# Taking unread TensorE matmuls out of the FFN of a two-block vision tower

## The chip, the cores and the metric

One core of a Trainium2 chip runs the whole network. The metric is device microseconds of that core, lower is better. PE is TensorE, DVE is VectorE, ACT is ScalarE, POOL is GpSimd, SP is SyncE.

## What is computed

Sixteen images of 3 x 96 x 96 are cut into 36 patches each, so there are T = 576 tokens of D = 192. Two blocks follow; the change lies in the FFN of the first one and touches the start of the second one's attention.

```
h = patches(x) @ W_proj.T + b_proj
h = h + attention0(layernorm(h))            # 12 heads of 64
xn = rmsnorm(layernorm(h)) * g_in           # FFN of block 0, quantised
xi = round(xn * 127 / max|xn|)
up, gate = split(xi @ ternary(w_in).T)      # 2 x 512 columns
y  = silu(gate) * up                        # scaled back by the row's factor
yi = round(rmsnorm(y) * g_out * 127 / max|.|)
h = h + (yi @ ternary(w_out).T) * scale
h = h + ttt_attention(layernorm(h))         # linear state per image, 12 heads of 16
h = h + mixture_of_8_experts(layernorm(h))  # top 2
```

## The kernel before

The tokens lie in NT = 5 tiles of up to 128 rows (the last has 64). Every engine has one program, written out by hand in its order of execution. Semaphores join them: each PSUM bank has one that counts how often it was filled (`wait_full`) and one that counts how often it was read out (`wait_evac`). PE executes strictly in the written order.

The FFN goes like this. DVE normalises the rows and rounds them; ACT takes the magic number off (`xi`, L1608); PE transposes each tile (`xiT`, L641); ACT copies the transposed tile to SBUF (L1612); PE multiplies by the quantised weights, two matmuls of 512 columns each for gate and for up (L651); ACT takes Silu of gate (L1620); DVE multiplies by up (L1143, `y`); POOL multiplies by `g_out` (L1834) and ACT squares and sums (L1628); DVE makes the argument of the power (L1158), POOL takes the power (L1799), DVE makes the scales (L1150 to L1153) and rounds (L1154); ACT takes the magic number off (`yi`, L1641); PE transposes (`yiT`, L675), ACT copies (L1634), PE multiplies by `w2q` (`down`, L681), and DVE adds to `h` (L1170) and normalises again for the next block (L939 to L948). PE transposes these rows (`x1T`, L533), ACT copies the high part (L1649), DVE subtracts for the low part (L1181), and when all five tiles are there PE starts `ttt_linear` (L698) of block 1.

The order on PE in gate and up is `FFN_ORDER`: `xiT` 0, 1, 2, then gate and up of tiles 0 and 1, then `xiT` 3 and 4, then gate and up of 2, 3 and 4. ACT's order at that place: `xi` and the copies of tiles 0 to 2, Silu of tile 0, `xi` and the copies of tiles 3 and 4, Silu of tile 1. POOL issues 12 loads of expert weights (L429, L430; experts 1 to 6) ahead of its first L1834.

`keep_awake(n)` issues n matmuls of 128 x 128 by 512 columns from constants into a bank that nobody else uses then (`IDLE`). Nothing reads the result. It is called behind the output projection (20), behind `xiT` of tile 2 (3), ahead of the loop over `yiT` and `down` (10), in that loop (3 between `yiT` and `down`, 4 behind it, 8 for tile 3), behind each `x1T` (2), and further on in the blocks behind (18 and 20, 2 a step, 4, 4, 2 a step, 10, 8, 5).

Of the kernel before, what the change touches and what calls it, by code (L numbers as in the profile page):

```python
# [44 lines left out]
def rows_of(i):  # L45
    return min(128, T - 128 * i)


def tower(nc, d, out):

    ctx = ExitStack()
    with ctx:
# [37 lines left out]
        def carve(at, *dims, rows=128, dt=F32):  # L90
            n = int(np.prod(dims))
            w = n if dt == F32 else (n + 1) // 2
            assert at[0] + w <= A2W, (at, w)
            v = arena[0:rows, at[0]:at[0] + w]
            at[0] += w
            if dt != F32:
                v = v.bitcast(dt)
            if len(dims) == 2:
                v = v.rearrange("p (a b) -> p a b", a=dims[0])
            if len(dims) == 3:  # L100
                v = v.rearrange("p (a b c) -> p a b c", a=dims[0], b=dims[1])
            if len(dims) == 4:
                v = v.rearrange("p (a b c e) -> p a b c e", a=dims[0], b=dims[1], c=dims[2])
            return v
# [18 lines left out]
        xiT = carve(at, 2, T, rows=HF, dt=F16)  # L123
# [115 lines left out]
        def loaded(name):  # L239
            name = "tables" if name in TABLES else name  # L240
            if name not in ld:
                ld[name] = sem(f"loaded_{name}")
            return ld[name]
# [139 lines left out]
        def claim(eng, *key):  # L383

            b, n = use[key]
            if n:
                eng.wait_ge(free[b], n)
            return bank[b]
# [6 lines left out]
        def wait_evac(eng, *key):  # L395
            b, n = use[key]
            eng.wait_ge(free[b], n + 1)

        def fills(ins, *key):
            ins.then_inc(full[use[key][0]], 1)  # L400
# [106 lines left out]
        def _(pe):  # L507
# [17 lines left out]
            def x_transposed(key, ln, tiles=range(NT)):  # L525

                pe.wait_ge(loaded("idf"), 16)
                for i in tiles:
                    r = rows_of(i)
                    bk = claim(pe, key, i)  # L530
                    pe.wait_ge(ln_x, NT * ln + i + 1)
                    for j in range(2):
                        ins = tr(bk[0:HF, 128 * j:128 * j + r], xc[0:r, i, HF * j:HF * j + HF], idf[0:r, 0:r])  # L533
                    fills(ins, key, i)
# [93 lines left out]
            def keep_awake(n):  # L628
                for _ in range(n):
                    mm(bank[IDLE][:, :], idh[:, :], tri[:, 0:1].broadcast_to([128, 512]), start=True, stop=True)  # L630

            pe.wait_ge(free[IDLE], idle_from)
            pe.wait_ge(loaded("tri"), 16)
            keep_awake(20)
            def xi_transposed(i):
                r = rows_of(i)
                bk = claim(pe, "xiT", i)
                pe.wait_ge(q_ready, i + 1)
                bv = bk[0:HF, :].bitcast(F16)
                for j in range(2):  # L640
                    ins = tr(bv[:, 128 * j:128 * j + r], xi[0:r, i, HF * j:HF * j + HF], idh[0:r, 0:r])  # L641
                fills(ins, "xiT", i)
# [10 lines left out]

            for key, i in FFN_ORDER:
                (xi_transposed if key == "xiT" else gate_up)(i)
                if (key, i) == ("xiT", 2):
                    keep_awake(3)

            bk = claim(pe, "wz")
            pe.wait_ge(bdw1_done, 1)  # L660
# [5 lines left out]
            fills(ins, "wz")  # L666
            for i in range(NT):
                r = rows_of(i)
                if i == 0:
                    keep_awake(10)  # L670
                bk = claim(pe, "yiT", i)
                pe.wait_ge(yi_done, i + 1)
                bv = bk[:, :].bitcast(F16)
                for m in range(4):
                    ins = tr(bv[:, 128 * m:128 * m + r], yi[0:r, i % 2, 128 * m:128 * m + 128], idh[0:r, 0:r])  # L675
                fills(ins, "yiT", i)
                keep_awake(3)
                wait_evac(pe, "yiT", i)
                bk = claim(pe, "down", i)
                for m in range(4):  # L680
                    ins = mm(bk[0:r, 0:D], yiT[:, i % 2, m, 0:r], w2q[:, m, :], start=m == 0, stop=m == 3)  # L681
                fills(ins, "down", i)
                keep_awake(8 if i == 3 else 4)
            for i in range(NT):
                x_transposed("x1T", 1, (i,))
                keep_awake(2)
            pe.wait_ge(tw_lo, 2)
            pe.wait_ge(zeroed, 3)
            for i in range(NT):
# [1269 lines left out]
```

## Time and profile before

| | |
|---|---|
| median of 3 runs | 292.29 us (290.72 to 292.51) |
| profiled execution, its own time | 292.76 us |
| its span | 291.0 us |
| PE busy | 241.4 us, 83% of the span |
| DVE busy | 203.7 us, 70% |
| ACT busy | 153.4 us, 53% |
| POOL busy | 105.2 us, 36% |
| unread matmuls (L630) | 173, 44.4 us busy |

A busy PE is no proof that PE sets the time: L630 alone is 44.4 of its 241.4 us. The page of the profile has a row of digits for the clock that PE was granted, 9 for full; it shows dips early in the kernel, in the attention, and in three or four places in the last third. How the time is made up is read from the chain of work that ended last, and where an engine waits, from the timelines.

### The profile page before, as it was taken

The numbers are of one execution on the slowest core, as the hardware profiler recorded it, in microseconds if no ns is written. First come the engines' busy times: TensorE is split into PE (matmuls) and PEld (weight loads), VectorE is DVE, ScalarE is ACT, GpSimd is POOL, SyncE is SP. The second block draws the span as 40 slices with busy tenths as digits, with TensorE's granted clock in tenths as the row PEclk, the third lists the DMA queues.
The fourth block names the chain that finished last, engine by engine and source line by source line (L and its number), as shares of the span: only waits on it lengthen the run. The fifth ranks groups of instructions, "written<-read, shape, count | busy, mean of one in ns | idle before, by whom it ended". The sixth has DMA issues, their size and how long they took to land.

```text
span 291.0 us, 6421 instructions
## 1 busy us (share of the span) xinstructions
PE 241.4 (83%) x2452; PEld 189.8 (65%) x2452; DVE 203.7 (70%) x567; ACT 153.4 (53%) x299; POOL 105.2 (36%) x129
## 2 busy tenths in 40 slices
PE   1956997993967966977788998998996779999995
PEld 1732565873957953423367694986566779999974
DVE  1668978678994499688859869388853346645675
ACT  4549466347698526664349663295402566544410
POOL 9021790021221047946370002005019874500750
PEclk9995799998795899999999999979998879999998
DMA  7997362324100051994500004200206999920222
GB/s 215 324 252 162 94 214 56 72 65 93 62 3 2 2 83 18 202 213 65 74 0 2 0 2 50 34 0 0 63 0 82 171 183 145 140 65 21 63 61 64
DMA packets 21236, 24.90 MB, mean 86 GB/s; under 512 B 11166, under 2 KB 16803, under 8 KB 20981
## 3 DMA queue, kind: packets, MB, share of 16 engines
q0 software_dynamic: 4992, 11.29, 24.7%
q1 hardware_dynamic: 16212, 13.19, 16.3%
q8 instruction: 20, 0.33, 0.4%
q14 instruction: 12, 0.09, 0.1%
HBM read 30.47 MB, written 3.44 MB: 117 GB/s over the span
## 4 chain that ended last, share of the span: by engine, by line
PE 47%; DVE 22%; ACT 9%; issue 6%; POOL 5%; DMA 2%; DVEq 0%; ACTq 0%
PE bank L878 12%; PE bank L890 5%; PE bank L545 5%; PE bank L630 5%; PE bank L561 3%; PE bank L602 2%; PE bank L721 2%; DVE arena_k L1008 2%; PE bank L590 2%; PE bank L698 2%; DMA arena_v<-in_w 2%; PE bank L575 2%; PE bank L616 1%; DVE arena L1154 1%; DVE h L1462 1%
## 5 line engine op out<-in xcount | busy, mean ns | idle before, releaser
L630 PE MATMUL bank<-tri,idh 128*128 128x512 f16 x173 | 44.4, 385 | 0.0
L630 PEld LDWEIGHTS bank<-tri,idh 128*128 128x128 f16 x173 | 16.1, 99 | 13.1 <-issue 0.6
L878 PE MATMUL bank<-arena,arena_v 96*128 96x180 f16 x192 | 20.6, 282 | 3.4 <-DVE arena L1380 3.4
L1799 POOL TENSOR_TENSOR rs<-arg,mhalf 128x1 f32<-128x1 f32 (+1 forms) x20 | 13.1, 686 | 26.8 <-DVE arg L943 23.1
L1393 DVE TENSOR_TENSOR arena<-bank,arena 128x360 f32<-128x360 f32 x16 | 8.4, 532 | 20.2 <-PE bank L878 19.9
L878 PEld LDWEIGHTS bank<-arena,arena_v 96*128 96x128 f16 x192 | 19.9, 116 | 4.0 <-DVE arena L1380 3.8
L1823 POOL TENSOR_TENSOR arena<-arena,ri 128x432 f32<-128x432 f32 x8 | 7.5, 943 | 38.8 <-DVE ri L1068 38.8
L1874 POOL DMA_INDIRECT arena<-x_scratch,arena x14 | 14.3, 1022 | 17.6 <-DVE arena L1434 13.6
L561 PE MATMUL bank<-arena,arena_k 96*128 96x288 f16 (+2 forms) x144 | 18.3, 286 | 0.0
L1748 ACT ACTIVATE arena<-bank 128x360 f32<-128x360 f32 x16 | 7.4, 468 | 19.5 <-PE bank L878 19.5
L1890 POOL DMA_INDIRECT arena_v<-y_scratch,arena x10 | 10.2, 1015 | 18.8 <-DMA y_scratch<-arena 16.0
L518 PE MATMUL bank<-arena_v,arena 128*128 128x192 f16 (+1 forms) x90 | 11.6, 294 | 5.9 <-DVE arena_v L957 5.9
L561 PEld LDWEIGHTS bank<-arena,arena_k 96*128 96x128 f16 x144 | 13.8, 98 | 3.5
L590 PE MATMUL bank<-arena_k,arena 128*64 128x72 f16 x288 | 11.4, 211 | 5.2 <-DVE arena L1015 5.2
L878 PE MATMUL bank<-arena,arena_k 96*128 96x180 f16 x192 | 15.7, 240 | 0.0
L878 PEld LDWEIGHTS bank<-arena,arena_k 96*128 96x128 f16 x192 | 15.2, 97 | 0.0
L590 PEld LDWEIGHTS bank<-arena_k,arena 128*64 128x64 f16 x288 | 10.6, 123 | 6.6 <-issue 6.4
L545 PE MATMUL bank<-arena_k,arena 96*128 96x384 f16 (+1 forms) x60 | 13.2, 394 | 1.5 <-DVE arena L974 1.5
L518 PEld LDWEIGHTS bank<-arena_v,arena 128*128 128x128 f16 (+1 forms) x90 | 9.0, 119 | 8.4 <-DVE arena_v L957 5.9
L1008 DVE TENSOR_TENSOR arena_k<-bank,arena_k 64x288 f16<-64x288 f32 x24 | 10.9, 454 | 4.6 <-ACT arena_k L1552 4.0
L441 POOL DMA_DIRECT2D arena_v<-in_w x4 | 4.3, 1069 | 25.8 <-ACT arena_v L436 25.8
L602 PE MATMUL bank<-arena,arena_v 72*128 72x36 f16 x288 | 9.1, 185 | 5.3 <-issue 4.2
(289 smaller groups left out, 644.9 us busy)
## 6 DMA issues: line engine op xcount, KB each, us to landing
arena_v<-in_w POOLq DMA_DIRECT2D x8, 384.0 KB, 6.3
arena_k<-in_w POOLq DMA_DIRECT2D x8, 384.0 KB, 9.5
arena_v<-in_xT SPq DMA_DIRECT2D x6, 288.0 KB, 3.8
arena_v<-in_wqkv SPq DMA_DIRECT2D x3, 576.0 KB, 11.1
arena_v<-v_scratch SPq DMA_DIRECT2D x32, 54.0 KB
v_scratch<-arena SPq DMA_DIRECT2D x4, 384.0 KB, 2.7
arena_v<-in_w POOLq DMA_DIRECT2D x8, 192.0 KB, 7.1
arena_k<-in_w POOLq DMA_DIRECT2D x8, 192.0 KB, 10.6
```

What stands on the lines that cost most here:

```text
L518: ins = mm(at_bank("embed", i)[0:r, 0:D], xpT[:, a_, k, 128 * i:128 * i + r], wp16[:, w_, k, :], start=k == 0 and n == 0, stop=k == KC - 1 ...
L545: ins = mm(bk[0:r, 0:384], x16[:, a_, j, 128 * i:128 * i + r], wqkv[:, w_, j, 1536 + 384 * c:1536 + 384 * c + 384], start=n + j == 0, stop ...
L561: ins = mm(bk[:, 0:c1 - c0], wqkv[:, w_, j, o + 128 * hp:o + 128 * hp + 128], x16[:, a_, j, c0:c1], start=m + j == 0, stop=m == 2 and j == 1)
L590: ins = mm(bk[64 * x:64 * x + 64, 72 * hp:72 * hp + 72], qT[:, a_, hp, NP * b:NP * b + 64], Kbd[:, w_, hp, b, :], start=n == 0, stop=n == 2)
L602: ins = mm(bk[:, 72 * hp + NP * x:72 * hp + NP * x + NP], Vbd[:, 2 * p + x, hp].rearrange("p y c x -> p (y c) x")[:, :, w_], PT[:, p % 2, ...
L630: mm(bank[IDLE][:, :], idh[:, :], tri[:, 0:1].broadcast_to([128, 512]), start=True, stop=True)
L878: ins = mm(bk[:, CAP * m:CAP * m + CAP], w13p[e][:, wx, j, f:f + 128], zp2[e % 2][:, zx, j, :], start=n == 0, stop=n == 5)
L890: ins = mm(bk[0:SH, D * s:D * s + D], actp2[e % 2][:, ax, m, SH * s:SH * s + SH], w2p[e][:, wx, m, :], start=n == 0, stop=n == 11)
L1008: ins = v.tensor_tensor(Kbd[o, 1, hp, 8 * n:8 * n + 8, NP * x:NP * x + NP], bk[o, 0:288].rearrange("p (b k) -> p b k", k=NP), Kbd[o, 0, hp ...
L1799: g.tensor_tensor(rs[0:r, o + i:o + i + 1], arg[0:r, o + i:o + i + 1], half_[0:r, 0:1], ALU.pow).then_inc(sem_out, 1)
L1874: nc.gpsimd.indirect_dma_start(zr[:, e - 1, D * k:D * k + D], None, x_scr[:, :], bass.IndirectOffsetOnAxis(ap=tok_at[:, k, e:e + 1], axis= ...
L1890: nc.gpsimd.indirect_dma_start(gat[0:r, x, i, :], None, y_scr[:, :], bass.IndirectOffsetOnAxis(ap=get_at[0:r, x, i:i + 1], axis=0)).then_i ...
```

## The change

In the FFN all calls of `keep_awake` go: the 20 behind the output projection, the 3 behind `xiT` of tile 2, the 10 ahead of the loop and the 39 in it, 72 in all. Behind each transposition `x1T` there are now 3 instead of 2, 5 more. All calls further behind stay.

```diff
             pe.wait_ge(free[IDLE], idle_from)
             pe.wait_ge(loaded("tri"), 16)
-            keep_awake(20)
             def xi_transposed(i):
...
             for key, i in FFN_ORDER:
                 (xi_transposed if key == "xiT" else gate_up)(i)
-                if (key, i) == ("xiT", 2):
-                    keep_awake(3)
...
             for i in range(NT):
                 r = rows_of(i)
-                if i == 0:
-                    keep_awake(10)
                 bk = claim(pe, "yiT", i)
...
                 fills(ins, "yiT", i)
-                keep_awake(3)
                 wait_evac(pe, "yiT", i)
...
                 fills(ins, "down", i)
-                keep_awake(8 if i == 3 else 4)
             for i in range(NT):
                 x_transposed("x1T", 1, (i,))
-                keep_awake(2)
+                keep_awake(3)
```

On PE, from the end of the output projection (L575) to the loop over tiles, the program before reads as follows; L641 is `xiT`, L651 gate and up, L664 a small product of weights, L675 `yiT`.

```order
L575 MATMUL bank<-arena 64x192 x18
L630 MATMUL bank<-tri,idh 128x512 x20
L641 MATMUL bank<-idh,arena 96x128 x6
L630 MATMUL bank<-tri,idh 128x512 x3
L651 MATMUL bank<-wiq,arena 128x512 x8
L641 MATMUL bank<-idh,arena 96x128 x2
```

The same place after, where `xiT` is L640 and gate and up are L650:

```order
L575 MATMUL bank<-arena 64x192 x18
L640 MATMUL bank<-idh,arena 96x128 x6
L650 MATMUL bank<-wiq,arena 128x512 x8
L640 MATMUL bank<-idh,arena 96x128 x2
```

The transposes now follow the output projection directly, and gate and up of tiles 0 and 1 follow the transposes. `xiT` of tile 3 still stands behind eight matmuls of 512 columns.

The second place is PE at the last tile of the loop and the first transposes of the next block. Before (L675 `yiT`, L681 `down`, L533 `x1T`, L698 `ttt_linear`):

```order
L675 MATMUL bank<-idh,arena 128x64 x4
L630 MATMUL bank<-tri,idh 128x512 x3
L681 MATMUL bank<-w2q,arena 64x192 x4
L630 MATMUL bank<-tri,idh 128x512 x4
L533 MATMUL bank<-idf,xc 96x128 x2
L630 MATMUL bank<-tri,idh 128x512 x2
...
L533 MATMUL bank<-idf,xc 96x64 x2
L630 MATMUL bank<-tri,idh 128x512 x2
L698 MATMUL bank<-arena_k,xnT 108x396 x18
```

After (L670 `yiT`, L675 `down`, L533 `x1T`, L691 `ttt_linear`):

```order
L670 MATMUL bank<-idh,arena 128x64 x4
L675 MATMUL bank<-w2q,arena 64x192 x4
L533 MATMUL bank<-idf,xc 96x128 x2
L630 MATMUL bank<-tri,idh 128x512 x3
...
L533 MATMUL bank<-idf,xc 96x64 x2
L630 MATMUL bank<-tri,idh 128x512 x3
L691 MATMUL bank<-arena_k,xnT 108x396 x18
```

Seven unread matmuls between `yiT` of the last tile and the first `x1T` are gone, and each of the five pairs of `x1T` is followed by one more than before, the last one ahead of `ttt_linear`. No other engine has a changed program.

## Rows read from the trace of the kernel before

**Rows 1.** Chain that ended last: start us, us, what; FFN and start of block 1.

```profile
100.28 0.95 PE bank L602 x36
...
120.22 2.53 POOL arena L1834 x2
122.76 0.52 POOL rs L1799
...
147.93 3.22 PE bank L698 x18
```

**Rows 2.** Stretch A:B of 4 us: length, busy us (x count) by engine, PE's clock.

```profile
128.00:132.00 4.00, 2.62 (x17) 1.19 (x16) 3.59 (x10) 2.39 (x5) 2.03 (x3) 1.00 1.08 209
```

**Rows 3.** The same stretch, instructions of L630 alone: PE, PEld, clock, DMA.

```profile
128.00:132.00 4.00, 2.06 (x9) 0.72 (x8) 1.00 1.08 209
```

**Rows 4.** Stretches of 2 us: PE, PEld, DVE, ACT, POOL, clock, DMA share, GB/s.

```profile
32.00:34.00 2.00, 2.00 (x12) 1.15 (x11) 2.00 (x3) 1.17 (x2) 2.00 (x1) 0.85 0.00 0
...
68.00:70.00 2.00, 0.09 (x3) 0.12 (x4) 1.96 (x5) 1.40 (x3) 0.00 (x0) 1.00 0.34 78
70.00:72.00 2.00, 1.86 (x36) 1.71 (x35) 1.93 (x6) 0.58 (x2) 0.91 (x1) 0.53 0.58 98
...
76.00:78.00 2.00, 2.00 (x60) 1.95 (x58) 1.93 (x4) 1.13 (x2) 0.00 (x0) 0.76 0.03 8
...
188.00:190.00 2.00, 2.00 (x22) 2.00 (x22) 0.24 (x2) 1.09 (x5) 0.00 (x0) 0.90 0.00 0
...
192.00:194.00 2.00, 2.00 (x15) 1.50 (x14) 1.78 (x5) 2.00 (x2) 0.00 (x0) 0.75 0.00 0
```

**Rows 5.** Timeline of PE, start of the FFN: start, us, instruction, idle before it.

```profile
108.73 4.53 PE L630 MATMUL bank<-tri,idh 128*128 128x512 f16 x20
115.47 0.97 PE L641 MATMUL bank<-idh,arena 128*96 128x128 f16 x6 [2.21 <-ACT arena L1608]
116.28 0.81 PE L630 MATMUL bank<-tri,idh 128*128 128x512 f16 x3
116.93 1.89 PE L651 MATMUL bank<-wiq,arena 96*128 96x512 f16 x8
118.89 0.59 PE L641 MATMUL bank<-idh,arena 128*96 128x128 f16 x4
```

**Rows 6.** Timeline of PE in other places where the clock was at 0.50.

```profile
26.01 10.20 PE L545 MATMUL bank<-arena_k,arena 96*128 96x384 f16 x42 [1.54 <-DVE arena L974]
...
72.78 1.24 PE L602 MATMUL bank<-arena,arena_v 72*128 72x36 f16 x36 [0.92 <-issue]
73.85 1.48 PE L616 MATMUL bank<-idh,arena 128*72 128x128 f16 x12
...
191.23 1.91 PE L630 MATMUL bank<-tri,idh 128*128 128x512 f16 x4
```

**Rows 7.** Timeline of ACT and DVE behind gate and up of the first tiles.

```profile
115.92 0.94 ACT L1612 ACTIVATE arena<-bank 96x256 f16<-96x256 f16 x3
...
119.69 0.68 ACT L1620 ACTIVATE arena<-bank,c 128x512 f32<-128x512 f32 x1
...
120.48 0.75 DVE L1143 SCALAR_TENSOR_TENSOR arena<-bank,c,arena 128x512 f32<-128x512 f32 x1 [1.34 <-ACT arena L1620]
```

**Rows 8.** Timeline of all engines at the last tile and `x1T`.

```profile
141.89 0.52 PE L681 MATMUL bank<-w2q,arena 128*64 128x192 f16 x4
...
143.22 0.38 PE L533 MATMUL bank<-idf,xc 128*96 128x128 f32 x2
143.44 0.60 PE L630 MATMUL bank<-tri,idh 128*128 128x512 f16 x2
...
146.08 1.60 DVE L1181 TENSOR_TENSOR xnT<-bank,xnT 96x256 f16<-96x256 f32 x5
146.30 0.28 PE L533 MATMUL bank<-idf,xc 64*96 64x64 f32 x2
...
146.63 0.27 ACT L1649 ACTIVATE xnT<-bank 96x128 f16<-96x128 f32 x1 [0.32 <-PE bank L533]
```

## The prediction

> **What bounds the kernel now.** I read four views: the chain of the work that ended last, the timelines of PE, ACT, DVE and POOL around the FFN, the busy time by stretches with the granted clock, and the same stretches for L630 alone. In the chain [rows 1] the reader sees PE leave at 101.2 us (100.28 + 0.95) and come back only at 147.93, with the first matmuls of `ttt_linear` (L698). All of the FFN in between is bounded by DMA, ACT, POOL and DVE; PE waits for them. So the unread matmuls (L630) hold up nothing there, and taking them out can give back almost nothing: between 128 and 132 us they are 2.06 of PE's 2.62 busy us [rows 2, 3], and the engine still stands idle for a third of it. What they do is visible in the clock. PE's clock is at 1.00 (2.4 GHz) in this stretch. Earlier, where PE was left with 0.09 us of work in 68 to 70, it falls to 0.50 (1.2 GHz) at 70 us [rows 4]. The question is therefore what a PE at 1.2 GHz costs: where it becomes late enough to be waited for.
>
> **Where the clock falls.** Today the 20 unread matmuls keep PE busy from 108.73 for 4.53 us [rows 5]; without them PE is idle from the end of the output projection to 115.47. That is longer than the idle piece ahead of 70 us, so I take 1.2 GHz at 115.47. In the loop over tiles PE would have 0.56 of 4 us to do (2.62 less 2.06), so it falls again there, whatever it did in between, and stands at 1.2 GHz at 141.9, when the last tile comes.
>
> **What 1.2 GHz costs.** Four unread matmuls of 512 columns take 1.91 us in a slow stretch [rows 6]; eight matmuls of 512 columns take 1.89 us in a fast one [rows 5]. So everything doubles: 0.215 us becomes 0.43 us for 512 columns, and in proportion 0.08 becomes 0.16 for 192. How long it stays: PE worked without a break from 26.01 and the clock rose at 32.6 (0.85 in 32 to 34 is 0.3 x 2 us at half), 6.6 us later; from 72.78 it rose at 76.96, 4.2 us later; where it fell with PE at work, at 189.6 (0.90 in 188 to 190), it was back at 193.0, 3.4 us later [rows 4, 6]. I use 3.4 to 6.6 us after unbroken work begins.
>
> **First term, gate and up of tiles 0 and 1.** The six transposes of `xiT` 0 to 2 are issued by 116.28 and ACT has copied the first of its three by about 116.3 (0.94 us for three from 115.92) [rows 5, 7]. `keep_awake(3)` is gone, so gate(0) starts at 116.4 where it started at 116.93: the 0.5 us given back pays for the slow transposes and the slow gate(0), and ACT's first Silu is hardly late. But PE issues gate and up of tiles 0 and 1 (8 matmuls) ahead of `xiT` of tile 3: 116.4 + 8 x 0.43 = 119.8, where it was 118.89 [rows 5]. With two slow transposes that is 1.05 us late. ACT's program puts the copies of `xiT` 3 and 4 ahead of Silu of tile 1, so that starts at 120.75 and not 119.69; the multiplication of DVE behind it, which waits for just this Silu, starts at 121.53 and not 120.48, and ends at 122.28 [rows 7]. POOL wants it at 121.48 (halfway through the two pieces of L1834, 120.22 + 2.53 / 2); it had 0.25 us to spare, less some 0.08 for the handing over. So POOL's second product is 0.88 us late, and so is the power behind it (L1799), the next piece of the chain, for which DVE waits [rows 1]. From there each tile goes through DVE, ACT, POOL and back with no slack, up to 147.7. If the clock rose before 119.8, which the earliest case allows, it is 0.6; I take **+0.85 us**, bounds 0 (the slack is larger than I read) and 0.9.
>
> The loop over tiles: `yiT` and `down` at 1.2 GHz add some 0.2 and 0.3 us each, but their readers come later. ACT copies `yiT` of the last tile behind another instruction, and DVE takes `down` after three other steps; the order of the engines covers it. Cost 0; if that cover were gone, 0.5 us once for the last tile.
>
> **Second term, the transposes `x1T`.** I give the times as in the profile of before; 0.85 is common to all. `down(4)` starts at 141.89 and lasts 0.64 us slow, and as no unread matmuls follow, `x1T(0)` starts at 142.53 where it was 143.22 [rows 8]. Now each tile has its pair of transposes (0.22 us today, 143.22 to 143.44; 0.44 slow) and three unread matmuls (3 x 0.43 = 1.28): 1.72 us a tile, where today a pair and two take 0.65. Wholly slow, the last pair, of 64 columns, would start at 142.53 + 4 x 1.72 = 149.4 and end at 149.63; today it starts at 146.30. The inputs are there, since PE comes to tiles 1 to 4 later than today. The clock rises 3.4 to 6.6 us after 141.89, between 145.3 and 148.5, and what is left then takes half: in the middle, 146.9 + (149.63 - 146.9) / 2 = 148.3. Behind it lie the rest of the pair's time (0.17), ACT's copy (0.27), DVE's subtraction (0.3) and the handing over (0.3 in all): 1.05, so `ttt_linear` starts at 149.3 and not 147.93. Today it starts 1.63 us behind the last pair, since DVE works off five subtractions in 1.60 us [rows 8]; part of the delay vanishes in that queue. **+1.4 us**, bounds +0.6 (clock at 145.3) and +2.2 (at 148.5). The third unread matmul costs up to 5 x 0.43 slow, but it keeps PE unbroken, so that `ttt_linear` starts at 2.4 GHz.
>
> **Sum.** Behind 147.93 the chain is serial through L698, and only its start moves. 0.85 + 1.4 = 2.25 us, bounds 0.6 and 3.1. The profiled run took 292.76 us (span 291.0 and 1.8 around it), which gives 295.0; the median of the runs is 292.29, so I expect 294.6 there. The measurement can tell about 1% from no change, and this is 0.8%.
>
> **The rivals.**
> (a) *The forecast*: late by 1.2 to 3.1 us, 293.5 to 295.9. Chance 0.58.
> (b) *The clock stays low into `ttt_linear`*, the case on the slow side. In `x1T` a quarter of PE's time is transposes (0.44 of 1.72). If these did not help to raise the clock, the stage would be slow throughout: the last unread matmul ends at 150.9, +3.0 us, and the 3.22 us of L698 at the head of the chain [rows 1] and part of what follows run at half speed, +2 to +3.2. With 0.85: 6.4 us, 298.7. It decides as soon as the rise comes after 149.5. Against it speaks that the clock rose at 76.96 behind 4.2 us of work of which 1.48 were transposes of L616 [rows 4, 6]; for it, that these were f16 and shorter. The Trainium skill ("TensorE: Matmul & The Clock Gate", Part 4) says that full clock does not engage for transpose mode; by that rule (b) would be the case, and the rise at 76.96 speaks against it. Chance 0.15.
> (c) *Nothing is waited for*: the slack in front of POOL and the queue of DVE swallow both delays. For it: PE is not in the chain for 46 us. Against it: 0.25 us of slack against 1.05. It gives 292.3, at most 293. Chance 0.17.
> (d) *Faster*: later in the kernel the clock falls in stretches of 3.4 us (as at 189.6) [rows 4]. A shifted start may spare one: 1.7 us less. To be faster by 1% it needs (c) and two of them. Chance 0.04.
> (e) *Slow beyond that*, an additional slow stretch behind 147.93 with the forecast: 1.7 us more, 296.3. Chance 0.06.
>
> **How the numbers follow.** Slower by over 1% is above 295.2: all of (b) and (e), and the upper sixth of (a): 0.15 + 0.06 + 0.1 = 0.31. Faster by over 1%: 0.04. The rest, 0.65, is within 1%. The range goes from 291.8 (case (c) with the scatter of the runs) to 297.2 (up to the lower edge of (b)) and leaves out (d) and most of (b). The range of (a) alone is 293.5 to 295.9.
>
> **What would show it.** In the profile of after: a clock of 0.50 at 115.5, and again from about 130 to between 145 and 150. First step: ACT's Silu of tile 1 starts some 1 us later than 119.69, and the wait of POOL's second L1834 is for DVE. Second: `x1T` begins some 0.7 us earlier than today against the end of the last `yiT`, takes 5 to 7 us and not 3.3, and L698 starts at 149.5 to 151. (b) is shown by a clock of 0.50 under the first L698, (c) by L698 at 148. A clock that never falls in the FFN would make the whole sum wrong.

## The result and the profile after

The median of 42 runs is 295.3 us, that of the kernel before in the same measurement 292.37. The two medians are 2.93 us or 1.0% apart. The ratio is 1.0082 with a 95% interval of 1.0056 to 1.0109, slower by 0.8%; it is formed from each kernel's fast executions alone, those within 1.5% of its fastest one, and comes out lower than that of the medians. The prediction had 294.6 and 0.8%, so the median came out 0.7 us above it, inside its range.

The profiled execution of after took 291.28 us, less than the one of before (292.76). Single executions of either kernel scatter by several us (289.2 to 297.4 before, 290.9 to 299.3 after), so the two traces are compared by stretches of the program and not by their ends. Two stretches hold the change. **S1** goes from PE's first `xiT` to DVE's first scaling of tile 0 (`am`, L1150 before, L1143 after). **S2** goes from there to the first matmul of `ttt_linear` (L698 before, L691 after).

| | before | after | |
|---|---|---|---|
| S1 | 123.30 - 115.47 = 7.83 | 123.33 - 114.65 = 8.68 | +0.85 |
| S2 | 147.93 - 123.30 = 24.63 | 149.95 - 123.33 = 26.62 | +1.99 |
| from there to the end of the span | 291.0 - 147.93 = 143.1 | 289.5 - 149.95 = 139.6 | -3.5 |

The clock, in the stretches of 2 us of the kernel after (length, PE, PEld, DVE, ACT, POOL, clock, DMA share, GB/s):

```profile
112.00:114.00 2.00, 0.00 (x0) 0.00 (x0) 1.93 (x5) 0.00 (x0) 2.00 (x3) 0.87 0.02 4
...
124.00:126.00 2.00, 2.00 (x9) 1.19 (x8) 1.45 (x4) 1.14 (x2) 1.09 (x2) 0.50 1.08 212
...
146.00:148.00 2.00, 2.00 (x9) 1.13 (x8) 1.28 (x4) 0.38 (x1) 1.80 (x5) 0.60 0.00 0
148.00:150.00 2.00, 1.81 (x10) 0.60 (x9) 0.71 (x2) 1.33 (x3) 1.94 (x9) 1.00 0.00 0
```

It falls to 1.2 GHz near 113.5 (0.87 leaves 0.5 us at half) and is back at 147.6 (0.60 leaves 1.6 us at half); every stretch between reads 0.50. Before it was 1.00 all the way.

The start of the FFN after, all engines but the weight loads:

```profile
114.65 1.11 PE L640 MATMUL bank<-idh,arena 128*96 128x128 f16 x6 [6.50 <-ACT arena L1601]
115.58 3.59 PE L650 MATMUL bank<-wiq,arena 96*128 96x512 f16 x8
118.97 0.72 PE L640 MATMUL bank<-idh,arena 128*96 128x128 f16 x4
119.42 0.57 ACT L1605 ACTIVATE arena<-bank 96x256 f16<-96x256 f16 x2 [1.12 <-PE bank L640]
119.67 1.31 POOL L1827 TENSOR_TENSOR arena<-arena,rows 128x512 f32<-128x512 f32 x1
119.89 0.67 ACT L1613 ACTIVATE arena<-bank,c 128x512 f32<-128x512 f32 x1
120.68 0.75 DVE L1136 SCALAR_TENSOR_TENSOR arena<-bank,c,arena 128x512 f32<-128x512 f32 x1 [2.33 <-ACT arena L1613]
121.51 1.27 POOL L1827 TENSOR_TENSOR arena<-arena,rows 128x512 f32<-128x512 f32 x1 [0.53 <-DVE arena L1136]
```

Against [rows 5, 7]: the eight matmuls take 3.59 us where they took 1.89, `xiT` of tile 3 comes 4.32 us behind the first `xiT` where it came 3.42 behind, ACT stands 1.12 us in front of its copy (new), Silu of tile 1 comes at 5.24 for 4.22, and POOL's two products, one piece of 2.53 us before [rows 1], are now two with 0.53 us between, for which DVE is named. The chain of after takes PE in here; before, POOL's loads stood in it up to the first product. Before:

```profile
119.69 0.53 POOL arena_k L430
```

After:

```profile
117.89 1.28 PE bank L650 x3
119.17 0.23 PE bank L640 x2
...
119.42 0.57 ACT arena L1605 x2
119.99 0.58 ACT arena L1613
...
120.68 0.76 DVE arena L1136
...
121.51 1.27 POOL arena L1827
```

And the end of S2 on PE, ACT and DVE after:

```profile
141.89 0.85 PE L675 MATMUL bank<-w2q,arena 128*64 128x192 f16 x4 [0.56 <-ACT arena L1627]
142.67 0.66 PE L533 MATMUL bank<-idf,xc 128*96 128x128 f32 x2
143.12 1.49 PE L630 MATMUL bank<-tri,idh 128*128 128x512 f16 x3
144.41 0.64 PE L533 MATMUL bank<-idf,xc 128*96 128x128 f32 x2
...
147.72 0.38 PE L533 MATMUL bank<-idf,xc 128*96 128x128 f32 x2
...
148.68 0.31 PE L533 MATMUL bank<-idf,xc 64*96 64x64 f32 x2
...
149.03 0.27 ACT L1642 ACTIVATE xnT<-bank 96x128 f16<-96x128 f32 x1 [0.52 <-PE bank L533]
149.41 0.29 DVE L1174 TENSOR_TENSOR xnT<-bank,xnT 96x128 f16<-96x128 f32 x1 [0.37 <-ACT xnT L1642]
149.95 1.36 PE L691 MATMUL bank<-arena_k,xnT 96*108 96x396 f16 x7 [0.19 <-DVE xnT L1174]
```

`x1T` begins 0.58 us earlier against `am` than in [rows 8] (19.34 for 19.92), goes at some 1.72 us a tile while the clock is low, and its last pair starts at 25.35 us behind `am` and not at 23.00. DVE, which had its five subtractions in one piece, now waits for each.

The last row of the table is not the change's: no instruction behind the start of `ttt_linear` differs. Before, PE was at half speed in four stretches there, after in two. The first of those before, 189.6 to 193.0, is in [rows 4]; the kernel after has it 2.4 us later, 192.0 to 195.4, with the program. Two of the others it does not have. After:

```profile
192.00:194.00 2.00, 2.00 (x10) 1.31 (x9) 1.83 (x7) 1.96 (x3) 0.00 (x0) 0.50 0.00 0
194.00:196.00 2.00, 2.00 (x13) 1.67 (x12) 1.79 (x5) 2.00 (x2) 0.00 (x0) 0.65 0.00 0
...
218.00:220.00 2.00, 2.00 (x20) 1.52 (x19) 0.01 (x1) 0.03 (x1) 1.04 (x1) 1.00 0.04 8
...
238.00:240.00 2.00, 2.00 (x28) 2.00 (x26) 1.48 (x6) 1.67 (x4) 1.45 (x2) 1.00 1.00 132
```

Before, the same two stretches, with PE as busy:

```profile
218.00:220.00 2.00, 2.00 (x15) 2.00 (x14) 0.00 (x0) 0.47 (x1) 1.70 (x4) 0.50 0.14 35
...
238.00:240.00 2.00, 2.00 (x16) 1.99 (x15) 0.98 (x5) 1.41 (x3) 1.34 (x3) 0.50 1.11 185
```

Between 150 and 284 us the time at half speed, read from the stretches of 2 us, is 13.6 us before and 6.8 after; half of the difference, 3.4 us, is about the 3.5 of the table. In the traces of the experiments PE's program behind `ttt_linear` is the same, and yet the number and place of these stretches differ from one execution to the next: 10.2 to 10.3 us of low clock go with 140.6 to 142.5 us from L698 to the end of the span, 13.6 to 13.7 with 143.0 to 143.8, and 20.4 with 144.9 (after_x0 aside, whose low clock reaches into `ttt_linear`). Much of the scatter comes from there. Some of it arises ahead of the FFN, whose first `xiT` lies between 114.40 and 118.13 us in the twelve traces. So S1 and S2 carry the argument, and the medians agree with their sum, 2.84 us.

### The profile page after: what moved, and what is told of

It reads as the page before. It is cut to its first block, busy times and chain, and to the rows that moved or that the text cites. A ratio compares the mean times of both kernels' runs of the same rounds, so it can differ in the third digit from the quotient of the medians.

```text
span 289.5 us, 6287 instructions
## 1 busy us (share of the span) xinstructions
PE 232.2 (80%) x2385; PEld 184.2 (64%) x2385; DVE 204.6 (71%) x567; ACT 153.8 (53%) x299; POOL 105.7 (37%) x129
## 4 chain that ended last, share of the span: by engine, by line
PE 47%; DVE 28%; ACT 7%; issue 6%; POOL 2%; DVEq 0%; ACTq 0%
PE bank L871 11%; PE bank L630 6%; PE bank L883 5%; PE bank L545 4%; DVE arena_k L1001 3%; PE bank L714 2%; PE bank L602 2%; PE bank L590 2%; PE bank L691 2%; DVE st L932 1%; DVE arena L1008 1%; DVE arena L1147 1%; PE bank L650 1%; PE bank L616 1%; DVE h L1455 1%
## 5 line engine op out<-in xcount | busy, mean ns | idle before, releaser
L630 PE MATMUL bank<-tri,idh 128*128 128x512 f16 x106 | 29.6, 409 | 0.0
L1867 POOL DMA_INDIRECT arena<-x_scratch,arena x14 | 14.8, 1059 | 17.6 <-DVE arena L1427 13.6
L871 PE MATMUL bank<-arena,arena_v 96*128 96x180 f16 x192 | 15.7, 240 | 3.3 <-DVE arena L1373 3.3
L871 PEld LDWEIGHTS bank<-arena,arena_v 96*128 96x128 f16 x192 | 15.0, 97 | 4.1 <-DVE arena L1373 3.8
L630 PEld LDWEIGHTS bank<-tri,idh 128*128 128x128 f16 x106 | 10.5, 105 | 8.5 <-issue 1.4
L545 PE MATMUL bank<-arena_k,arena 96*128 96x384 f16 (+1 forms) x60 | 12.9, 387 | 1.5 <-DVE arena_k L963 1.5
## 6 DMA issues: line engine op xcount, KB each, us to landing
arena_v<-in_w POOLq DMA_DIRECT2D x8, 192.0 KB, 7.2
arena_k<-in_w POOLq DMA_DIRECT2D x8, 192.0 KB, 11.3
```

The lines of the kernel that those rows point to most:

```text
L545: ins = mm(bk[0:r, 0:384], x16[:, a_, j, 128 * i:128 * i + r], wqkv[:, w_, j, 1536 + 384 * c:1536 + 384 * c + 384], start=n + j == 0, stop ...
L871: ins = mm(bk[:, CAP * m:CAP * m + CAP], w13p[e][:, wx, j, f:f + 128], zp2[e % 2][:, zx, j, :], start=n == 0, stop=n == 5)
L1867: nc.gpsimd.indirect_dma_start(zr[:, e - 1, D * k:D * k + D], None, x_scr[:, :], bass.IndirectOffsetOnAxis(ap=tok_at[:, k, e:e + 1], axis= ...
```

## The experiments

In what follows S1 and S2 are read from each trace as above. "Before" is 7.83 and 24.63, "after" 8.68 and 26.62.

**The two halves apart.** front_off takes only what stands ahead of the loop:

```diff
-            keep_awake(20)
...
-                if (key, i) == ("xiT", 2):
-                    keep_awake(3)
...
-                if i == 0:
-                    keep_awake(10)
```

> Of the kernel before, only the 33 unread matmuls ahead of the loop over tiles go (20, 3, 10); those of the loop and the 2 behind each x1T stay. Two stretches are read in the trace. S1 goes from PE's first xiT to DVE's first am (the scaling behind POOL's first power): 7.83 us before, 8.68 after the whole change. S2 goes from there to the first matmul of ttt_linear: 24.63 before, 26.62 after. My theory: the 1 us that a slow gate and up costs is all in S1, so S1 is 8.7 and S2 24.6 to 25.3 (the loop's own unread matmuls raise the clock again before the last tile); the time is 0.3 to 0.5% longer. Rival, the two delays are one and come from the loop alone: S1 7.8, time as before.

tail_off takes the rest, with the same 20 and 3 left in:

```diff
-                if i == 0:
-                    keep_awake(10)
...
-                keep_awake(3)
...
-                keep_awake(8 if i == 3 else 4)
...
-                keep_awake(2)
+                keep_awake(3)
```

> The other part alone: the 20 and the 3 stay, the 10 and all 39 in the loop go, and 3 stand behind each x1T. My theory: S1 7.8 as before, clock at 0.50 when x1T begins, S2 26 to 27, the time 0.5 to 0.9% longer. Rival (nothing waits for the slow transposes, DVE's queue swallows it): S2 24.7, time as before.

Measured, front_off: S1 8.69, S2 24.63; ratio 1.0079 (1.0035 to 1.0124). tail_off: S1 7.84, S2 26.35; ratio 1.0075 (1.0045 to 1.0106). The timelines (first `xiT`, first `am`, first of `ttt_linear`) of front_off:

```profile
115.49 1.11 PE L640 MATMUL bank<-idh,arena 128*96 128x128 f16 x6 [6.54 <-ACT arena L1603]
...
124.18 0.21 DVE L1145 TENSOR_SCALAR am<-am,rs 128x1 f32<-128x1 f32 x1 [0.60 <-POOL rs L1794]
...
148.81 4.69 PE L693 MATMUL bank<-arena_k,xnT 96*108 96x396 f16 x36 [0.80 <-DVE xnT L1176]
```

and of tail_off:

```profile
114.92 0.97 PE L641 MATMUL bank<-idh,arena 128*96 128x128 f16 x6 [1.07 <-ACT arena L1604]
...
122.76 0.21 DVE L1146 TENSOR_SCALAR am<-am,rs 128x1 f32<-128x1 f32 x1 [0.39 <-POOL rs L1795]
...
149.11 4.69 PE L694 MATMUL bank<-arena_k,xnT 96*108 96x396 f16 x36 [0.19 <-DVE xnT L1177]
```

So there are two delays, each in its own stretch, and the rivals that make them one, or none, fall. In the traces they are +0.86 and +1.72; together 2.58, against 2.84 for the whole change. The ratio of front_off is more than the 0.3 to 0.5% that was expected, and more than its 0.86 us (0.3%) would give, which lies just outside its interval. Its trace shows nothing of an excess; the medians of all its executions and of those of the kernel before beside them, 293.71 and 292.31 us, are 0.5% apart.

Five traces read 8.68 or 8.69 for S1 with a slow gate and up, four read 7.82 to 7.84 without the delay. But the 0.85 between the traces of before and after is not all of one kind. POOL's row of 12 loads begins 1.61 us ahead of the first `xiT` in some executions (before, front_off, tail_off among them) and 1.34 us ahead in others (after is one). In front_off, with the early row, POOL waits 0.80 us for DVE:

```profile
122.35 1.27 POOL L1829 TENSOR_TENSOR arena<-arena,rows 128x512 f32<-128x512 f32 x1 [0.80 <-DVE arena L1138]
```

In after, with the late row, it waits 0.53, and the rest is POOL's own lateness. With the late row and a fast PE, S1 is 8.10 in the one trace that has both (transposing, below). So the slow PE costs 0.86 us with the early row and 0.58 with the late one; what sets the start of the row was not tried.

**Whose wait is the first term?** silu_first leaves PE's program alone and has ACT copy `xiT` 3 and 4 behind Silu of tile 1:

```diff
             xi_quantised(range(3))
+            xi_copied(range(3))
...
                 if s == 0:
                     xi_quantised(range(3, NT))
+                if s == 1:
+                    xi_copied(range(3, NT))
```

> The changed kernel, and ACT copies xiT of tiles 3 and 4 behind Silu of tile 1 and not ahead of it; nothing on PE changes. My theory of the first term (the 0.86 us come from ACT's order: Silu of tile 1 stands behind copies that a slow PE delivers late): S1 returns from 8.69 to 7.8 to 7.9 with the clock still at 0.50 there, S2 stays at 26 to 26.6. Rival (the slow gate and up themselves are late): S1 stays at 8.5 or more.

Measured: S1 7.82, S2 26.35, ratio to the kernel before 1.0072 (1.0036 to 1.0108). The profiled execution came to the FFN 2.7 us later than before's, so only the stretches are read. Its rows:

```profile
118.13 1.11 PE L640 MATMUL bank<-idh,arena 128*96 128x128 f16 x6 [5.53 <-ACT arena L1601]
119.06 3.53 PE L650 MATMUL bank<-wiq,arena 96*128 96x512 f16 x8
...
122.64 0.75 DVE L1136 SCALAR_TENSOR_TENSOR arena<-bank,c,arena 128x512 f32<-128x512 f32 x1 [0.83 <-PE bank L650]
...
122.84 2.57 POOL L1832 TENSOR_TENSOR arena<-arena,rows 128x512 f32<-128x512 f32 x2
...
125.95 0.21 DVE L1143 TENSOR_SCALAR am<-am,rs 128x1 f32<-128x1 f32 x1 [0.38 <-POOL rs L1797]
```

PE is as slow as in the kernel after (3.53 us for the eight), DVE's product of tile 1 even waits 0.83 us for PE, but it ends at 123.39, before POOL is through its first product, and POOL's two are one piece again. Its row of loads is the early one (1.61), so it is to be held against the 7.83 of before. The first term needs ACT's order, as the prediction had it; the slow gate and up by themselves cost S1 nothing. The time does not tell it from the changed kernel's: the intervals overlap.

**The unread matmuls behind x1T.** after_x2 and after_x0 are the changed kernel with

```diff
                 x_transposed("x1T", 1, (i,))
-                keep_awake(3)
+                keep_awake(2)
```

or with no call there.

> The changed kernel with 2 instead of 3 unread matmuls behind each x1T, that is the removal without the addition. My theory: the clock rises no earlier, and each tile takes 0.43 us less while it is slow, so S2 falls from 26.6 to 25.6 to 26.2 and ttt_linear still starts at 2.4 GHz (its first 18 matmuls take 3.2 us): 0.2 to 0.4% faster than the changed kernel. Rival (the third one buys the clock): with 2 the clock is still at 0.50 under L698, its first 18 take 4 to 6 us, and the kernel is slower than the changed one.

> The changed kernel with no unread matmul behind x1T at all. My theory: PE waits for DVE between the pairs, the clock stays at 0.50, S2 is only 24.8 to 25.2, but the first 18 matmuls of ttt_linear take 5.5 to 6.4 us and not 3.2, and part of what follows is slow too: 3 to 5 us more than the kernel before, 1 to 1.7%, so more than the changed kernel loses. Rival (ttt_linear raises the clock by itself quickly enough): 0.3 to 0.5% above the kernel before, better than the changed one.

| | S1 | S2 | ratio to before |
|---|---|---|---|
| after (3) | 8.68 | 26.62 | 1.0082 (1.0056 to 1.0109) |
| after_x2 | 8.69 | 25.90 | 1.0104 (1.0052 to 1.0156) |
| after_x0 | 8.69 | 24.62 | 1.0183 (1.0127 to 1.0238) |

With 2, S2 is 0.72 us shorter than with 3 and `ttt_linear` still starts at 2.4 GHz, although its execution had the low clock until 148.9: the 36 matmuls at its head take 4.69 us in both. So the addition alone costs 0.7 us in this trace. The times don't confirm it: the ratio is above that of the changed kernel and not 0.2 to 0.4% below, with intervals that overlap. With none, the last pair is in time and S2 as before (24.8 to 25.2 was expected), but `ttt_linear` pays (timeline of PE, after_x0):

```profile
147.01 0.42 PE L533 MATMUL bank<-idf,xc 64*96 64x64 f32 x2 [0.18 <-DVE xc L940]
148.64 8.06 PE L690 MATMUL bank<-arena_k,xnT 96*108 96x396 f16 x36 [1.21 <-DVE xnT L1173]
```

8.06 us for 4.69. From the start of `ttt_linear` to PE's first matmul of the stage behind it (L713 here, L721 before) it is 19.79 us where the other traces read for this have 16.84 or 16.85: 2.95 us of the loss stay. With the first term that is 3.8 us; the medians of all executions, 296.31 and 292.31 us, are 4.0 apart.

**Do transposes hold the clock?** transposing is the kernel before with each unread matmul of the FFN and of `x1T` replaced by four unread transposes:

```diff
+            def keep_transposing(n):
+                for _ in range(4 * n):
+                    tr(bank[IDLE][:, :].bitcast(F16)[:, 0:128], idh[:, :], idh[:, :])
...
-            keep_awake(20)
+            keep_transposing(20)
```

> The kernel before, with every unread matmul of 512 columns in the FFN and behind x1T replaced by four unread transposes of 128 columns, so that PE is as busy as before. My theory (the clock answers to transposes as to matmuls): clock 1.00 through the FFN, S1 7.8, S2 24.6, time as before within 0.5%. Rival (transposes do not hold the clock, the rule behind case b of the prediction): the clock falls to 0.50 near 113 and stays there, S1 8.7 or more, the first 18 matmuls of ttt_linear take 4 to 6 us and not 3.2, and the kernel is 1 to 3% slower.

Measured: ratio 0.9988 (0.9935 to 1.0041), S2 24.64, S1 8.10. S1 is 0.27 over before, not from PE: POOL's first product lies 5.02 us behind the first `xiT` and not 4.73, since its row of loads is the late one. The clock:

```profile
128.00:132.00 4.00, 2.66 (x43) 2.34 (x41) 3.59 (x10) 2.39 (x5) 2.02 (x3) 1.00 1.09 212
...
140.00:144.00 4.00, 2.92 (x45) 2.64 (x46) 3.67 (x12) 1.91 (x4) 0.70 (x2) 1.00 0.74 95
```

It is 1.00 in every stretch from 108 to 160, where front_off reads 0.50 from 112 to 128. These f16 transposes (`nc.tensor.transpose`; the trace lists them as MATMUL) hold the clock as the matmuls do. Whether they alone would raise it was not tried.

**Unread matmuls on a slow PE.** slow_ten takes out the 20 and the 3 and leaves the 10 ahead of the loop.

```diff
-            keep_awake(20)
...
-                if (key, i) == ("xiT", 2):
-                    keep_awake(3)
```

> The kernel before without the 20 and the 3 alone: the 10 ahead of the loop stay and now meet a slow PE. My theory: they take up to 4.3 us and not 2.2 behind gate and up, yiT of tile 0 comes 1 to 3 us late, ACT waits for it and with it the whole loop: S1 8.7 and from there to the first matmul of ttt_linear 25.5 to 27.5, 2 to 3.5 us (0.7 to 1.2%) over the kernel before. Rival (ACT does not wait for yiT of tile 0): S2 24.6 and the time of front_off.

Measured: S1 8.69, S2 25.89, ratio 1.0148 (1.0079 to 1.0217), from four executions; 0.7 to 1.2% was expected. ACT waits for `yiT` of tile 0 as expected:

```profile
129.26 0.60 ACT L1631 ACTIVATE arena<-bank 128x512 f16<-128x512 f16 x1 [2.66 <-PE bank L672]
```

Its S2 is 1.26 us over that of front_off, which differs by these 10 alone. The 10 that cost nothing on a fast PE stand in the way on a slow one.

**Which of them are needed?** late_only keeps the 20 and the 3 and drops the 10 and those of tiles 0 to 2:

```diff
-                keep_awake(3)
+                keep_awake(3 if i >= 3 else 0)
...
-                keep_awake(8 if i == 3 else 4)
+                keep_awake((0, 0, 0, 8, 4)[i])
```

> The kernel before with its 20 and 3, without the 10 and without the unread matmuls of tiles 0 to 2 in the loop (7 each, 31 fewer in all); those of tiles 3 and 4 and the 2 behind each x1T stay. My theory (only the clock at the end of the loop matters): the clock falls near 127 and rises again between 138 and 142, S1 7.8, S2 24.6 to 25.0, time as before within 0.3%. Rival (the unread matmuls of tile 3 meet a slow PE and hold up yiT of tile 4): S2 25.3 to 26.5.

Measured: S1 7.83, S2 24.62, ratio 0.999 (0.9938 to 1.0041). The clock falls at 125.4, earlier than expected, and is back at 139.1 (0.86 and 0.73 in these two stretches):

```profile
124.00:126.00 2.00, 0.38 (x4) 0.24 (x4) 1.23 (x3) 2.00 (x5) 0.44 (x2) 0.86 1.04 200
138.00:140.00 2.00, 2.00 (x8) 0.68 (x6) 1.82 (x9) 1.02 (x2) 0.00 (x0) 0.73 1.03 141
```

31 of the 72 unread matmuls did nothing for S1 and S2, nor for the time as far as it can be told (0.6%): the clock in the middle of the loop is worth nothing here, and only its two ends matter.

**Better than both?** The start of the loop is bounded by POOL's loads once PE is fast. freed_start has the kernel before, ACT's order of silu_first, and three of the six pairs of loads inside the loop:

```diff
-            for e in range(1, E - 1):
+            for e in range(1, 4):
                 expert_high(pool, e)
...
                 if s >= 1:
                     power(arg2, s, s - 1, NT, pow2)
+                if 1 <= s < 4:
+                    expert_high(pool, s + 3)
```

> A candidate for better than both: the kernel before with all its unread matmuls, ACT's order as in silu_first, and POOL's loads of experts 4 to 6 issued one by one behind its powers in the loop and not all ahead of its first product. My theory (with a fast PE the start of the loop is bounded by POOL's 12 loads): S1 falls from 7.83 to 6.9 to 7.2, S2 stays at 24.6, 0.2 to 0.3% faster, which is at the edge of what the time can tell. Rival (a load in the loop delays POOL's product): S1 7.0 and S2 25 or more, no gain.

freed_later puts them one turn later (`2 <= s < 5`, `s + 2`).

> freed_start again, with the loads of experts 4 to 6 each one turn of the loop later, behind the powers of tiles 1, 2 and 3, where POOL stood idle 1.5 to 2.5 us. My theory (in freed_start the first load held up POOL's product of tile 2, which cost 1.16 us of S2): S1 7.0 as there, S2 back to 24.6 to 24.8, 0.7 us less than the kernel before in all, 0.2 to 0.3%, again at the edge of what the time can tell. Rival (any load in the loop costs): S2 25.5 or more.

freed_start: S1 6.99, S2 25.80, ratio 1.0022 (0.9979 to 1.0066). freed_later: S1 7.00, S2 24.65, ratio 0.9998 (0.9963 to 1.0033). The gain, 0.8 us over S1 and S2, is in the trace of freed_later, and the 1.17 us lost in freed_start are gone, so the theory of the place holds; but the measurement does not show the kernel to be faster, and it isn't claimed. How the load cost time in freed_start was not as I had written, though. The rows of DVE:

```profile
122.21 1.83 DVE L1154 TENSOR_SCALAR arena<-arena,qs 128x512 f32<-128x512 f32 x1
```

and of POOL:

```profile
121.89 0.57 POOL L430 DMA_DIRECT2D arena_k<-in_w  x1
122.47 1.27 POOL L1839 TENSOR_TENSOR arena<-arena,rows 128x512 f32<-128x512 f32 x1
```

DVE's rounding of tile 0 takes 1.83 us: it starts under POOL's load, POOL's product follows at once, and DVE ends 0.30 us behind that product. In the kernel before the same rounding takes 0.67, but it meets a product of POOL too, and ends 0.29 us behind it:

```profile
123.22 1.27 POOL L1834 TENSOR_TENSOR arena<-arena,rows 128x512 f32<-128x512 f32 x1
...
124.11 0.67 DVE L1154 TENSOR_SCALAR arena<-arena,qs 128x512 f32<-128x512 f32 x1
```

So what differs is how long it has to wait, and the excess, 1.16, is the whole loss of S2. POOL's product was not late for anybody; it held DVE up. The Trainium skill ("SBUF — State Buffer", section "Who interferes with whom") says that a DVE instruction that uses both of its pairs of ports, as a `tensor_scalar` in SBUF can, and a GpSimd instruction exclude each other: whoever issues first has the shared pair, and the other is blocked until it is through. The rows agree that DVE gets its rounding done only behind POOL, with 1.16 us. They don't show the order: DVE's row starts 0.26 us ahead of the product, but under the load, and which of the two kept it out was not tried.

## Why the prediction was right, and where it was not

The sum was 2.25 us, the traces show 2.84, the medians 2.93, and the ratio gives 0.0082 x 292.37 = 2.4 us (1.6 to 3.2). So the forecast was right in its kind and some 0.6 us short in its size, nearly all of it in the second term. Step by step:

- **Nothing is given back.** Right: the loop itself, from `am` to `down` of the last tile, is 18.59 us before and 18.56 after, with 45 unread matmuls less in it and ahead of it and the clock at half.
- **The clock is low at 115.47 and falls again in the loop.** The first is right (it fell at 113.5). Between the two it never rose: 34 us at 1.2 GHz. The text had taken 3.4 to 6.6 us of unbroken work for enough. PE worked without a break from 114.65 to 127.0, through gate and up, and the clock did not move; in silu_first it did, 4.3 us into the same work (it reads 0.50 to 122.4). The upper bound of 6.6 held for `x1T` and failed here. It cost nothing, since the prediction took gate and up of the first tiles as slow throughout.
- **First term, +0.85.** Measured +0.85 (0.86 in front_off alone), and by the mechanism named: gate(0) 0.53 us earlier against `xiT` (0.5 said), Silu of tile 1 1.02 late (1.05), DVE's product 1.02 late, and silu_first takes it all back. POOL's wait is 0.80 in front_off (0.88 said). In the execution of after it is only 0.53, and 0.27 of the 0.85 is POOL's late row of loads, of which the prediction knew nothing; that the sum is met there to the hundredth is luck.
- **The loop costs 0.** Right, as above. slow_ten shows how thin that is: `yiT` of tile 0 can be waited for by ACT if unread matmuls stand ahead of it.
- **Second term, +1.4.** The mechanism is right and the size was too small: +1.99, inside the bounds of 0.6 to 2.2. The clock rose 5.7 us after `down` of the last tile began and not in the middle, 5.0, which makes the last pair start 2.35 us late, where the sum had about 1.9; and from its start to `ttt_linear` it takes 1.27 us where the sum had 0.1 + 1.05. (2.35 + 1.27 - 1.63, the same way before, is 1.99.) In tail_off, where the rise came earlier, the term is 1.72. So this term has no fixed size; it follows the moment at which the clock comes back.
- **The third unread matmul keeps PE unbroken, so that `ttt_linear` starts fast.** Missed in part. Some are needed: without any, 2.95 us are lost behind. But in the trace of after_x2 two did it as well as three, and the third only adds 0.7 us.
- **Rival (b), transposes don't help to raise the clock**: falls. `x1T`, a quarter transposes, raised it, and a PE kept busy by nothing but its own work and transposes held it. What the Trainium skill says of transpose mode ("TensorE: Matmul & The Clock Gate", Part 4) did not hold for the f16 transposes of this kernel: 1.00 from 108 to 160.
- **Rival (c), nothing is waited for**: falls in S1 and in S2.
- **Rivals (d) and (e), low stretches further behind**: they were given small chances and 1.7 us each; in the traces the low stretches move the end by over 3 us, up and down, with the change and without it. Half of the difference in low clock between the two traces, 3.4 us, is more than the change. For a single profile that matters: it made the trace of after shorter than that of before. The medians average over them.

## What to carry to other kernels

Ask of unread work not how much of the engine it fills but at which places the engine's own work becomes late when the clock is low: here at the first two tiles and at the last one, while 31 of 72 unread matmuls in between held up a clock that nobody used. Put them where PE would stand idle anyway, close ahead of dense work that others wait for; on a PE that is already slow each costs twice and can stand in front of real work. And where a slow producer hurts through a consumer's written order (a copy ahead of a Silu), reordering the consumer gave the time back in the trace (S1 7.82) without any clock.

## What the runs showed of the hardware

- PE worked without a break for 12 us at 1.2 GHz in the kernel after (114.65 to 127.0: gate and up, then small products) and the clock stayed; in silu_first it rose 4.3 us into the same work, in front_off and slow_ten 12.9 and 12.6 us after its start, and in other places after 3.4 to 6.6 us of unbroken work. How soon it comes back can't be relied on to a few us. What decides it was not tried.
- The clock can fall with PE at work: it did at 189.6 in the kernel before, with PE busy 2.00 of the 2 us [rows 4].
- Unread f16 transposes hold the clock at 1.00 as unread matmuls do (transposing, 108 to 160 us).
- The same program of PE, behind `ttt_linear`, has two to four stretches at half speed in one execution or another, at different places: 6.8 to 20.4 us of low clock, and 139.6 to 144.9 us to the end of the span.
- DVE's rounding of 512 columns ends 0.28 to 0.30 us behind the product of POOL that it meets. It took 0.67 us in the kernel before and 1.83 in freed_start, as it started late or early under POOL's work.
